# One of six weight chunks made in an earlier stage, and three conversions moved

## The chip, the cores and the metric

The kernel runs on the 8 cores of one Trainium2 chip. Each core takes 4 of the 32 sequences (256 tokens) and works alone; nothing is exchanged. The time is that of the slowest core, in device microseconds. A core has TensorE (PE in the profile: matrix products and transposes), VectorE (DVE), ScalarE (ACT), GpSimd (POOL), and SyncE (SP), which here issues loads. Each runs its own list of instructions in order and waits on semaphores. Results of TensorE land in PSUM; everything else lies in SBUF.

## What is computed

Two layers, each a cross-attention and a feed-forward network (FFN) with a residual sum around each. In the first attention keys, queries, values and the weights of the softmax are rounded to 8-bit levels; the first FFN has ternary weights w1, w2, w3. The last FFN has ternary weights by groups of 64, rounded in bf16:

```python
def ternary_quant(w_fp32, g=64):
    w = w_fp32.astype(bfloat16)
    w_g = w.reshape(-1, g)
    scale = clip(mean(abs(w_g), axis=-1), 1e-08, None)
    q = clip(round(w_g / scale), -1, 1)
    w_hat = (q * scale).reshape(w.shape)
    return w + stop_gradient(w_hat - w)

wq_gu = ternary_quant(w_gate_up)          # 2048 x 256
gate, up = split(x @ wq_gu.T, 2)
h = silu(gate) * up
out = rms_norm(h) @ ternary_quant(w_proj).T   # 256 x 1024
```

The sum `w + (w_hat - w)` is done literally, in bf16, so a chunk of weights goes through it too.

## The kernel before

Four stages follow each other, each a block in which every engine has its own list; a stage begins when all engines have ended the one before.

1. `l0_keys_values`: projects keys, queries and values of all 2048 context tokens, rounds them, turns them with TensorE. Keys are cut into three bf16 parts; the second and the third cut are GpSimd's (L538, L540, four groups). At the stage's end VectorE scales and rounds the values in SBUF (L633 to L642), moves turned key tiles from PSUM (L590, every other tile; ScalarE moves the others, L469), TensorE turns the rounded values, and VectorE (L646) and ScalarE (L526) move them to `v_int`. ScalarE also makes the ternary weights of the first FFN as int8 (`tern8`, tanh at L480).
2. `l0_attention`: 32 rows of work (16 heads, 2 token tiles), n = 0 to 31. TensorE makes scores, VectorE scales them and finds the least (L1077, the longest work of the stage), ScalarE takes the exponential, TensorE turns the bytes, ScalarE or VectorE moves them, GpSimd spreads them to bf16 (L1145), TensorE weighs the values. Between these spreadings, at fixed n, GpSimd's list had other work: the bias added to x at n = 4 (L1140), the conversion of `tern8` to bf16 `tern` at n = 8, 12 and 16 (L1137, one of three weights each), the mask of the second attention at n = 20. Before the loop GpSimd issues the load of all group weights (L658, L660).
3. `l0_project_ffn`: output projection, first FFN, and folding of weights for the second attention.
4. `l1_attention_ffn`: second attention (rotations L1793, scores, softmax), last FFN.

The group weights come in six chunks, n = 0 to 5, of 128 x 1024 numbers: four of gate and up, two of the projection. VectorE sums each group's absolute values (`group_sums`, L668) and makes scale and inverse (`group_scales`, three small steps). GpSimd then takes six steps for each chunk: divide (L688), clip to int8 (L689), back to bf16 (L690), scale (L697), subtract w (L710), add w (L711). TensorE turns the chunk (`turn_groups`, L726) and ScalarE moves it (`move_groups`).

Before the change GpSimd makes chunk 0 and the first three steps of chunk 1 at the start of stage 3, the rest of chunk 1 and three steps of chunk 2 at its end (behind the gain products of the FFN), and in stage 4 in this order: the rest of chunk 2, four steps of chunk 3, the softmax products of the first two sequences (L1779, each behind VectorE's sums), the rest of chunk 3, chunk 4, chunk 5. The last product of the kernel needs chunk 5.

Of the kernel before, what the change touches and what calls it, by code (L numbers as in the profile page):

```python
# [14 lines left out]
ALU = mybir.AluOpType  # L15
# [165 lines left out]
def start(k):  # L181
# [11 lines left out]
    k.wp = k.sb("wp", [P, KB, D])  # L193
    k.bias_p = k.sb("bias_p", [P, D])
# [4 lines left out]
        "start", "vec_steps pool_steps ident_ready later_loaded tern8_ready tern_ready")  # L199
    with nc.Block() as block:  # L200
# [30 lines left out]
NW = 3  # L231


def l0_keys_values(k):
# [78 lines left out]
    with nc.Block() as block:  # L313
# [215 lines left out]
        def _(pool):  # L529
# [125 lines left out]

def load_groups(k, pool):

    pool.dma_start(k.g_w[:, 0:4].rearrange("p a (b i) f -> p (a b) (i f)", b=1024 // D),  # L658
                   k.ins["L1_ffn_w_gate_up"].rearrange("(b p) n -> p b n", p=P)).then_inc(k.g_loaded, DMA)
    pool.dma_start(k.g_w[:, 4:6].rearrange("p a i f -> p a (i f)"),  # L660
                   k.ins["L1_ffn_w_proj"].rearrange("(a p) n -> p a n", p=P)).then_inc(k.g_loaded, DMA)


def group_sums(k, vec, first, end, to=None):

    some = slice(first, end)
    vec.wait_ge(k.g_loaded, 2 * DMA)
    vec.tensor_reduce(k.g_inv[:, some] if to is None else to, k.g_w[:, some], AX.X, ALU.add,  # L668
# [13 lines left out]

def ternary_groups(k, pool, n):

    hat, q8, w = k.g_hat[:], k.g_q8[:], k.g_w[:, n]
    link = pool_chain(k, pool)
    pool.wait_ge(k.g_scaled, n + 1)
    link(pool.tensor_tensor(hat, w, k.g_inv[:, n].unsqueeze(2).to_broadcast([P, NGR, GROUP]), ALU.mult))  # L688
    link(pool.tensor_scalar(q8, hat, 1.0, -1.0, ALU.min, ALU.max))  # L689
    link(pool.tensor_scalar(hat, q8, 1.0, 0.0, ALU.mult, ALU.add))  # L690
# [15 lines left out]
def detour(k, pool, n):  # L706

    hat, w = k.g_hat[:], k.g_w[:, n]
    link = pool_chain(k, pool)
    link(pool.tensor_tensor(hat, hat, w, ALU.subtract))  # L710
    pool.tensor_tensor(w, w, hat, ALU.add).then_inc(k.g_made, 1)  # L711
    pool.wait_ge(k.g_made, n + 1)
# [8 lines left out]
def turn_groups(k, pe, n, to):  # L721

    pe.wait_ge(k.g_made, n + 1)
    rows = flat(k.g_w[:, n])
# [16 lines left out]
def l1_begin(k):  # L741

    k.g_w = k.sb_later("g_w", [P, NR, NGR, GROUP], BF16)
    k.g_scale = k.sb_later("g_scale", [P, NR, NGR], BF16)
    k.g_inv = k.sb_later("g_inv", [P, NR, NGR])
# [18 lines left out]
    (k.g_loaded, k.g_summed, k.g_scaled, k.g_made, k.g_turned, k.g_moved) = k.sems(  # L764
        "g", "loaded summed scaled made turned moved")
# [186 lines left out]
def l0_attention(k):  # L952
# [62 lines left out]
    with nc.Block() as block:  # L1015
# [55 lines left out]
        def _(vec):  # L1071
# [26 lines left out]
            group_scales(k, vec, 0, 2)  # L1098
# [28 lines left out]
        def _(pool):  # L1127
# [30 lines left out]
def l0_project_ffn(k):  # L1158
# [73 lines left out]
    with nc.Block() as block:  # L1232
# [79 lines left out]
        def _(vec):  # L1312
# [43 lines left out]
            for t in range(NT):  # L1356
                for j in range(2):
# [48 lines left out]
        def _(pool):  # L1406
# [5 lines left out]
            make_groups(k, pool, 0)  # L1412
# [604 lines left out]
```

## Time and profile before

| | us |
|---|---|
| median of 3 runs (lowest to highest) | 260.98 (259.83 to 261.2) |
| the profiled execution | 259.02 |
| its span, by core | 255.1 to 257.2 |
| TensorE busy (share of the span) | 201.1 (78%) |
| VectorE busy | 210.3 (82%) |
| ScalarE busy | 175.7 (68%) |
| GpSimd busy | 164.9 (64%) |

Busy shares are averages over four stages with different limits, so they do not say which engine a change must relieve. The stages begin on the slowest core near 0, 67.6, 164.0 and 199.7 us. In the timelines every row is an instruction, or several alike in a run (x2): its start, its length (from the first start to the last end, waits for a resource inside the instruction included), what it writes and reads, and in brackets how long the engine stood without work before it and what ended that. The granted clock is the share of full rate that TensorE was given.

### The profile page before, as it was taken

The numbers are of one execution on the slowest core, as the hardware profiler recorded it, in microseconds if no ns is written. First come the engines' busy times: TensorE is split into PE (matmuls) and PEld (weight loads), VectorE is DVE, ScalarE is ACT, GpSimd is POOL, SyncE is SP. The second block draws the span as 40 slices with busy tenths as digits, with TensorE's granted clock in tenths as the row PEclk, the third lists the DMA queues.
The fourth block names the chain that finished last, engine by engine and source line by source line (L and its number), as shares of the span: only waits on it lengthen the run. The fifth ranks groups of instructions, "written<-read, shape, count | busy, mean of one in ns | idle before, by whom it ended". The sixth has DMA issues, their size and how long they took to land. (4 is left out here: it accounts for less than half of the span.)

```text
span 257.1 us, 4882 instructions; the slowest of 8 cores (255.1 to 257.2 us)
## 1 busy us (share of the span) xinstructions
PE 201.1 (78%) x1865; PEld 133.3 (52%) x1865; DVE 210.3 (82%) x455; ACT 175.7 (68%) x214; POOL 164.9 (64%) x116
## 2 busy tenths in 40 slices
PE   4589999847586877768667848866786999999795
PEld 3466666537153453434434436532464986764474
DVE  1758588896799999999998998496896599958765
ACT  3317878897698999999998996577877002565410
POOL 8004563630525779689798768799388975999700
PEclk9999999997978899999997999997998699999999
DMA  3999400000599970000000000200000000000001
GB/s 70 281 269 325 118 1 0 3 0 3 93 221 269 301 231 20 0 3 0 3 0 3 0 5 3 82 0 3 0 0 1 3 3 0 0 3 0 0 3 41
DMA packets 9908, 15.15 MB, mean 59 GB/s; under 512 B 1341, under 2 KB 7549, under 8 KB 9662
## 3 DMA queue, kind: packets, MB, share of 16 engines
q1 hardware_dynamic: 7550, 13.28, 17.6%
q0 software_dynamic: 2336, 1.57, 4.6%
q8 instruction: 15, 0.25, 0.4%
q14 instruction: 7, 0.06, 0.1%
HBM read 16.16 MB, written 0.26 MB: 64 GB/s over the span
## 5 line engine op out<-in xcount | busy, mean ns | idle before, releaser
L1077 DVE TENSOR_SCALAR_CACHE_REDUCE neg_scores<-ps_s,neg_q_step 128x1024 f32<-128x1024 f32 x64 | 80.0, 1274 | 4.0 <-PE ps_s L1024 4.0
L1145 POOL TENSOR_SCALAR probsT<-words 128x2048 bf16<-128x2048 uint8 x31 | 58.5, 1897 | 21.7 <-ACT words L1000 12.8
L1106 ACT ACTIVATE probs<-neg_scores,exp_bias 128x2048 uint8<-128x2048 f32 x32 | 63.8, 1996 | 3.0 <-DVE exp_bias L1082 2.9
L1024 PE MATMUL ps_s<-kT,qT 128*128 128x512 bf16 x128 | 37.6, 400 | 7.8 <-DVE neg_scores L1077 5.4
L1034 PE MATMUL ps_w<-ident,probs 128*128 128x128 bf16 x244 | 20.0, 228 | 16.1 <-DVE words L998 9.8
L1034 PEld LDWEIGHTS ps_w<-ident,probs 128*128 128x128 bf16 x244 | 15.7, 102 | 29.4 <-issue 26.2
L538 POOL TENSOR_TENSOR rest<-kf,parts 128x1024 f32<-128x1024 f32 x4 | 8.5, 2130 | 23.1 <-ACT parts L454 23.1
L1000 ACT ACTIVATE words<-ps_w 128x1024 uint16<-128x1024 uint16 x20 | 20.3, 1017 | 3.1 <-PE ps_w L1034 3.1
L354 PE MATMUL ps_k<-w_qkv,condT 128*128 128x256 f32 x64 | 18.1, 416 | 4.2 <-DMA condT<-in_condT 4.0
L1048 PE MATMUL ps_o<-v_int,probsT 128*128 128x16 bf16 x512 | 17.6, 170 | 4.2 <-POOL probsT L1145 2.3
L1024 PEld LDWEIGHTS ps_s<-kT,qT 128*128 128x128 bf16 x128 | 9.3, 99 | 21.4 <-DVE neg_scores L1077 15.6
L1048 PEld LDWEIGHTS ps_o<-v_int,probsT 128*128 128x128 bf16 x512 | 16.2, 97 | 4.8 <-POOL probsT L1145 2.6
L354 PEld LDWEIGHTS ps_k<-w_qkv,condT 128*128 128x128 f32 x64 | 12.0, 209 | 8.5 <-DMA w_qkv<-in_W_k 4.3
L697 POOL TENSOR_TENSOR g_hat<-g_hat,g_scale 128x1024 bf16<-128x1024 bf16 x6 | 11.4, 1896 | 5.6 <-DVE f_h L1378 4.7
L385 PE MATMUL ps_v<-condT,w_qkv 128*128 128x512 f32 x32 | 14.5, 596 | 0.0
L710 POOL TENSOR_TENSOR g_hat<-g_hat,g_w 128x1024 bf16<-128x1024 bf16 x6 | 12.9, 2158 | 0.4
L688 POOL TENSOR_TENSOR g_hat<-g_w,g_inv 128x1024 bf16<-128x1024 bf16 x6 | 11.5, 1911 | 2.6 <-POOLq L1015 2.2
L406 PE MATMUL ps_t<-ident,parts 128*128 128x128 bf16 x128 | 9.7, 241 | 4.2 <-DVE kT L590 2.6
L711 POOL TENSOR_TENSOR g_w<-g_w,g_hat 128x1024 bf16<-128x1024 bf16 x6 | 12.7, 2122 | 0.5
L540 POOL TENSOR_TENSOR parts<-rest,parts 128x1024 bf16<-128x1024 f32 x4 | 8.5, 2129 | 5.3 <-ACT parts L458 5.3
L406 PEld LDWEIGHTS ps_t<-ident,parts 128*128 128x128 bf16 x128 | 8.8, 110 | 5.6 <-DVE kT L590 3.0
L1592 ACT ACTIVATE a_ex<-a_sm 128x512 f32<-128x512 f32 x4 | 2.5, 626 | 12.2 <-DVE a_sm L1665 12.2
(329 smaller groups left out, 475.5 us busy)
## 6 DMA issues: line engine op xcount, KB each, us to landing
w_o<-in_W_oH SPq DMA_DIRECT2D x1, 2048.0 KB, 25.4
condT<-in_condT SPq DMA_DIRECT2D x3, 512.0 KB, 9.0
w<-in_L_ffn_w1T SPq DMA_DIRECT2D x1, 1024.0 KB, 12.8
w<-in_L_ffn_w2T SPq DMA_DIRECT2D x1, 1024.0 KB, 14.4
w<-in_L_ffn_w3T SPq DMA_DIRECT2D x1, 1024.0 KB, 17.8
g_w<-in_L_ffn_w_gate_up POOLq DMA_DIRECT2D x1, 1024.0 KB, 18.0
uqT<-in_W_uqT SPq DMA_DIRECT2D x1, 768.0 KB, 9.9
wqr<-in_W_qr_twice SPq DMA_DIRECT2D x1, 768.0 KB, 16.2
```

Source lines behind the costliest of these rows:

```text
L354: pe.matmul(ps_k[:, i, :], condT[:, b, tok], w[:, b, D:2 * D], start=(b == 0), stop=False)
L385: last = pe.matmul(ps_v[n % 2][:], w[:, b, 2 * D + c * P:2 * D + (c + 1) * P], condT[:, b, j * 512:(j + 1) * 512], start=(b == 0), stop=(b ...
L406: last = pe.transpose(ps_t[i % TURNED][:, a, :], rows[:, a, :], k.ident16[:])
L710: link(pool.tensor_tensor(hat, hat, w, ALU.subtract))
L711: pool.tensor_tensor(w, w, hat, ALU.add).then_inc(k.g_made, 1)
L1000: eng.activation(to, source, ACT.Copy).then_inc(words_by_act, 1)
L1024: last = pe.matmul(ps_s[m % SLOTS][:, j * 512:(j + 1) * 512], k.qT[:, t, h % 2, h // 2, :], k.kT[:, h // 2, cols], start=True, stop=True)
L1034: last = pe.transpose(to, rows[:, b * P:(b + 1) * P], k.ident16[:])
L1048: last = pe.matmul(k.ps_o[:, n * HD0:(n + 1) * HD0], probsT[:, n % BUFS, b, r, :], k.v_int[:, b, r, h * HD0:(h + 1) * HD0], start=(b + r = ...
L1077: vec.tensor_scalar(neg[:, n % NEGS, c * HALF:(c + 1) * HALF], ps_s[m % SLOTS][:], k.neg_q_step[:, t, h:h + 1], None, ALU.mult, ALU.min, a ...
L1106: act.activation(probs[:, n % BUFS, :], neg[:, n % NEGS, :], ACT.Exp, bias=bias[:, n % BUFS:n % BUFS + 1], scale=-1.0, accum_out=k.expsum[ ...
L1145: pool.tensor_scalar(probsT[:, n % BUFS], flat(words[:, n % WORD_BUFS]).bitcast(U8).rearrange("p (b n r) -> p b r n", r=2, n=P), 1.0, 0.0, ...
```

## The change

The first chunk has tiles of its own (`g_first`; `g_w` keeps the other five). Its load is issued by GpSimd in stage 1, behind the query rows and ahead of cuts 1 to 3; VectorE sums it at the end of stage 1 and makes its scale at the start of stage 2. GpSimd divides it before the attention's loop and takes the other steps at n = 4 (clip and back), 8 (scale), 12 (subtract) and 16 (add). The conversions of w1 and w2 to bf16 move behind the last cut in stage 1; that of w3, and the bias, move ahead of the attention's loop. In stage 3 GpSimd makes chunk 1 and three steps of chunk 2, then the rest of chunk 2; in stage 4 it begins with chunk 3. VectorE's sums of the chunks move on by one, and stage 4 has one sum fewer ahead of the softmax.

```diff
@@ start @@
+    k.g_first = k.sb("g_first", [P, NGR, GROUP], BF16)
+    k.g_scale = k.sb("g_scale", [P, NR, NGR], BF16)
+    k.g_inv = k.sb("g_inv", [P, NR, NGR])
...
+def ternary_to_bf16(k, pool, j):
+    pool.tensor_scalar(k.tern[:, j], k.tern8[:, j], 1.0, 0.0, ALU.mult, ALU.add).then_inc(k.tern_ready, 1)
@@ l0_keys_values, GpSimd @@
             ins.then_inc(q_rows_ready, 1)
+            load_first_groups(k, pool)
             for g in range(1, NG):
                 cut(g)
+            for j in range(2):
+                pool.wait_ge(k.tern8_ready, j + 1)
+                ternary_to_bf16(k, pool, j)
@@ l0_keys_values, VectorE @@
             for n in range(3):
                 vec.wait_ge(v_turned, n + 1)
                 vec.tensor_copy(flat(k.v_int[:, 2 * n:2 * n + 2]), v_banks[n])
+            group_sums(k, vec, 0, 1)
@@ helpers @@
+def group_rows(k, n):
+    return k.g_first[:] if n == 0 else k.g_w[:, n - 1]
+def load_first_groups(k, pool):
+    pool.dma_start(k.g_first[:].rearrange("p (b i) f -> p b (i f)", b=1024 // D),
+                   k.ins["L1_ffn_w_gate_up"].rearrange("(b p) n -> p b n", p=P)[:, 0:1024 // D]).then_inc(k.g_first_loaded, DMA)
 def load_groups(k, pool):
-    pool.dma_start(k.g_w[:, 0:4].rearrange("p a (b i) f -> p (a b) (i f)", b=1024 // D),
-                   k.ins["L1_ffn_w_gate_up"].rearrange("(b p) n -> p b n", p=P)).then_inc(k.g_loaded, DMA)
+    pool.dma_start(k.g_w[:, 0:3].rearrange("p a (b i) f -> p (a b) (i f)", b=1024 // D),
+                   k.ins["L1_ffn_w_gate_up"].rearrange("(b p) n -> p b n", p=P)[:, 1024 // D:]).then_inc(k.g_loaded, DMA)
...
 def group_sums(k, vec, first, end, to=None):
-    vec.wait_ge(k.g_loaded, 2 * DMA)
+    if first == 0:
+        vec.wait_ge(k.g_first_loaded, DMA)
+    else:
+        vec.wait_ge(k.g_loaded, 2 * DMA)
...
-def ternary_groups(k, pool, n):
+def divide_groups(k, pool, n):
     link = pool_chain(k, pool)
     pool.wait_ge(k.g_scaled, n + 1)
+    link(pool.tensor_tensor(k.g_hat[:], group_rows(k, n), k.g_inv[:, n].unsqueeze(2).to_broadcast([P, NGR, GROUP]), ALU.mult))
+def clip_groups(k, pool):
+    link = pool_chain(k, pool)
     link(pool.tensor_scalar(q8, hat, 1.0, -1.0, ALU.min, ALU.max))
     link(pool.tensor_scalar(hat, q8, 1.0, 0.0, ALU.mult, ALU.add))
...
@@ l0_attention, VectorE @@
+            group_scales(k, vec, 0, 1)
             for n in range(N0 + 3):
                 if n in (N0 + 1, N0 + 2):
-                    group_sums(k, vec, n - N0 - 1, n - N0)
+                    group_sums(k, vec, n - N0, n - N0 + 1)
...
-            group_scales(k, vec, 0, 2)
+            group_scales(k, vec, 1, 3)
@@ l0_attention, GpSimd @@
             prepare.clear(pool)
+            ternary_to_bf16(k, pool, 2)
+            pool.wait_ge(k.later_loaded, 2 * DMA)
+            pool.tensor_tensor(k.x[:], k.x[:], k.bias_p[:].unsqueeze(1).to_broadcast([P, NT, D]), ALU.add).then_inc(k.biased, 1)
+            divide_groups(k, pool, 0)
             for n in range(N0 - 1):
-                if n in (8, 12, 16):
-                    j = (n - 8) // 4
-                    pool.wait_ge(k.tern8_ready, NW)
-                    pool.tensor_scalar(k.tern[:, j], k.tern8[:, j], 1.0, 0.0, ALU.mult, ALU.add).then_inc(k.tern_ready, 1)
                 if n == 4:
-                    pool.wait_ge(k.later_loaded, 2 * DMA)
-                    pool.tensor_tensor(k.x[:], k.x[:], k.bias_p[:].unsqueeze(1).to_broadcast([P, NT, D]), ALU.add).then_inc(k.biased, 1)
+                    clip_groups(k, pool)
+                if n == 8:
+                    scale_groups(k, pool, 0)
+                if n == 12:
+                    subtract_groups(k, pool, 0)
+                if n == 16:
+                    add_groups(k, pool, 0)
@@ l0_project_ffn, VectorE and GpSimd @@
-                        group_sums(k, vec, 2, 3, to=ps_sums)
-                        group_scales(k, vec, 2, 3, sums=ps_sums)
+                        group_sums(k, vec, 3, 4, to=ps_sums)
+                        group_scales(k, vec, 3, 4, sums=ps_sums)
...
-            make_groups(k, pool, 0)
-            ternary_groups(k, pool, 1)
+            make_groups(k, pool, 1)
+            ternary_groups(k, pool, 2)
...
             pool.wait_ge(h16_ready, NT)
-            scale_groups(k, pool, 1)
-            detour(k, pool, 1)
-            ternary_groups(k, pool, 2)
+            scale_groups(k, pool, 2)
+            detour(k, pool, 2)
@@ l1_attention_ffn, VectorE and GpSimd @@
-            group_sums(k, vec, 3, 4, to=ps_sums[0])
-            rope(0)
-            rope(1)
-            group_scales(k, vec, 3, 4, sums=ps_sums[0])
-            rope(2)
-            rope(3)
-            group_sums(k, vec, 4, 5, to=ps_sums[1])
-            group_scales(k, vec, 4, 5, sums=ps_sums[1])
+            for n in range(G):
+                rope(n)
+            group_sums(k, vec, 4, 5, to=ps_sums)
+            group_scales(k, vec, 4, 5, sums=ps_sums)
...
-            scale_groups(k, pool, 2)
-            detour(k, pool, 2)
             round_groups(k, pool, 3)
```

## Rows read from the trace of the kernel before

**Rows 1.** The first line of the page: span, and the spans of all cores.

```profile
span 257.1 us, 4882 instructions; the slowest of 8 cores (255.1 to 257.2 us)
```

**Rows 2.** The chain that ended last: start us, us, engine, tile, line.

```profile
216.23 1.04 POOL a_probs L1779
...
243.20 0.61 PE ps_as L726 x8
```

**Rows 3.** Timeline of GpSimd, 192 to 215: start us, us, operation, [idle before <-releaser].

```profile
192.78 2.12 POOL L711 TENSOR_TENSOR g_w<-g_w,g_hat 128x1024 bf16<-128x1024 bf16 x1
...
198.09 1.04 POOL L690 TENSOR_SCALAR g_hat<-g_q 128x1024 bf16<-128x1024 int8 x1
...
214.31 1.04 POOL L1779 TENSOR_TENSOR a_probs<-a_ex,a_total 128x512 f32<-128x512 f32 x1 [2.17 <-DVE a_total L1670]
```

**Rows 4.** Timelines of ScalarE and TensorE at the same boundary.

```profile
197.29 1.05 ACT L734 ACTIVATE wguT<-ps_o 128x1024 bf16<-128x1024 bf16 x1
...
199.66 5.43 PE L1793 MATMUL ps_aq<-qc,wqr 96*128 96x128 f32 x32 [1.80 <-PEq L1232]
```

**Rows 5.** TensorE by half microseconds: stretch, length, busy, granted clock, DMA.

```profile
201.00:201.50 0.50, 0.50 (x5) 0.53 0.00 0
...
204.00:204.50 0.50, 0.50 (x5) 0.55 0.00 0
```

**Rows 6.** TensorE on core 7: its timeline, and the same table by other stretches.

```profile
198.47 6.65 PE L1793 MATMUL ps_aq<-qc,wqr 96*128 96x128 f32 x32 [1.80 <-PEq L1232]
...
196.00:198.00 2.00, 0.59 (x2) 0.90 0.01 4
```

**Rows 7.** Timeline of VectorE, first stage.

```profile
39.24 1.67 DVE L605 TENSOR_TENSOR w_ratio<-w_plus,w_minus 128x3 f32<-128x3 f32 x1
...
47.98 1.29 DVE L590 COPY kT<-ps_t 128x1024 bf16<-128x1024 bf16 x2
...
56.26 0.68 DVE L633 TENSOR_SCALAR v_step<-vmax 128x2 f32<-128x2 f32 x1
...
57.18 1.29 DVE L636 TENSOR_SCALAR vT<-vT,vinv 128x2048 f32<-128x2048 f32 x1
...
61.58 1.22 DVE L642 TENSOR_SCALAR vT<-vT 128x2048 bf16<-128x2048 f32 x1
...
65.54 0.68 DVE L646 COPY v_int<-ps_k 128x1024 bf16<-128x1024 bf16 x1
```

**Rows 8.** Timeline of GpSimd, first stage, and one conversion in the attention.

```profile
38.75 2.13 POOL L540 TENSOR_TENSOR parts<-rest,parts 128x1024 bf16<-128x1024 f32 x1 [1.76 <-ACT parts L458]
...
47.56 2.13 POOL L540 TENSOR_TENSOR parts<-rest,parts 128x1024 bf16<-128x1024 f32 x1 [1.17 <-ACT parts L458]
...
54.79 2.13 POOL L540 TENSOR_TENSOR parts<-rest,parts 128x1024 bf16<-128x1024 f32 x1 [1.17 <-ACT parts L458]
...
99.21 1.90 POOL L1137 TENSOR_SCALAR tern<-tern 128x2048 bf16<-128x2048 int8 x1
```

**Rows 9.** Timelines of ScalarE and TensorE, end of the first stage.

```profile
60.33 3.09 PE L406 MATMUL ps_t<-ident,parts 128*128 128x128 bf16 x32 [0.59 <-ACT kT L469]
...
66.28 1.02 ACT L526 ACTIVATE v_int<-ps_k 128x1024 bf16<-128x1024 bf16 x1
...
67.59 1.46 PE L1024 MATMUL ps_s<-kT,qT 128*128 128x512 bf16 x6 [1.80 <-PEq L313]
```

**Rows 10.** Timelines of VectorE and GpSimd: the attention's start, and a group sum.

```profile
68.22 1.28 DVE L1077 TENSOR_SCALAR_CACHE_REDUCE neg_scores<-ps_s,neg_q_step 128x1024 f32<-128x1024 f32 x1 [2.00 <-PE ps_s L1024]
...
77.69 1.90 POOL L1145 TENSOR_SCALAR probsT<-words 128x2048 bf16<-128x2048 uint8 x1 [6.17 <-ACT words L1000]
...
178.88 1.22 DVE L668 TENSOR_REDUCE ps_ft<-g_w 128x16 f32<-128x1024 bf16 x1
```

**Rows 11.** Timelines of TensorE and VectorE behind the mask, inside the attention.

```profile
138.04 0.56 PE L1048 MATMUL ps_o<-v_int,probsT 128*128 128x16 bf16 x16 [1.96 <-POOL probsT L1145]
...
139.08 1.28 DVE L1077 TENSOR_SCALAR_CACHE_REDUCE neg_scores<-ps_s,neg_q_step 128x1024 f32<-128x1024 f32 x1 [0.52 <-PE ps_s L1024]
```

More of the change, by code:

```diff
@@ L199, in start @@
         "start", "vec_steps pool_steps ident_ready later_loaded tern8_ready tern_ready")
+    (k.g_first_loaded, k.g_loaded, k.g_summed, k.g_scaled, k.g_made, k.g_turned, k.g_moved) = k.sems(
+        "g", "first_loaded loaded summed scaled made turned moved")
     with nc.Block() as block:
@@ L653 @@
 NGR = 1024 // GROUP
+def group_rows(k, n):
[3 more added lines that the diff above has]
+                   k.ins["L1_ffn_w_gate_up"].rearrange("(b p) n -> p b n", p=P)[:, 0:1024 // D]).then_inc(k.g_first_loaded, DMA)
 def load_groups(k, pool):
[L658 to L660 removed]
+    pool.dma_start(k.g_w[:, 0:3].rearrange("p a (b i) f -> p (a b) (i f)", b=1024 // D),
+                   k.ins["L1_ffn_w_gate_up"].rearrange("(b p) n -> p b n", p=P)[:, 1024 // D:]).then_inc(k.g_loaded, DMA)
+    pool.dma_start(k.g_w[:, 3:5].rearrange("p a i f -> p a (i f)"),
                    k.ins["L1_ffn_w_proj"].rearrange("(a p) n -> p a n", p=P)).then_inc(k.g_loaded, DMA)
@@ L666, in group_sums @@
     some = slice(first, end)
-    vec.wait_ge(k.g_loaded, 2 * DMA)
-    vec.tensor_reduce(k.g_inv[:, some] if to is None else to, k.g_w[:, some], AX.X, ALU.add,
+    if first == 0:
+        vec.wait_ge(k.g_first_loaded, DMA)
+    else:
+        vec.wait_ge(k.g_loaded, 2 * DMA)
+    vec.tensor_reduce(k.g_inv[:, some] if to is None else to, group_rows(k, first).unsqueeze(1), AX.X, ALU.add,
                       apply_absolute_value=True).then_inc(k.g_summed, end - first)
@@ L680, in group_scales, with ternary_groups @@
     vec.reciprocal(k.g_inv[:, some], k.g_scale[:, some]).then_inc(k.g_scaled, end - first)
-def ternary_groups(k, pool, n):
-    hat, q8, w = k.g_hat[:], k.g_q8[:], k.g_w[:, n]
+def divide_groups(k, pool, n):
     link = pool_chain(k, pool)
     pool.wait_ge(k.g_scaled, n + 1)
-    link(pool.tensor_tensor(hat, w, k.g_inv[:, n].unsqueeze(2).to_broadcast([P, NGR, GROUP]), ALU.mult))
+    link(pool.tensor_tensor(k.g_hat[:], group_rows(k, n), k.g_inv[:, n].unsqueeze(2).to_broadcast([P, NGR, GROUP]), ALU.mult))
+def clip_groups(k, pool):
+    hat, q8 = k.g_hat[:], k.g_q8[:]
+    link = pool_chain(k, pool)
     link(pool.tensor_scalar(q8, hat, 1.0, -1.0, ALU.min, ALU.max))
     link(pool.tensor_scalar(hat, q8, 1.0, 0.0, ALU.mult, ALU.add))
+def ternary_groups(k, pool, n):
+    divide_groups(k, pool, n)
+    clip_groups(k, pool)
 def scale_groups(k, pool, n):
@@ L706, in detour, with subtract_groups, add_groups @@
 def detour(k, pool, n):
-    hat, w = k.g_hat[:], k.g_w[:, n]
+    subtract_groups(k, pool, n)
+    add_groups(k, pool, n)
+def subtract_groups(k, pool, n):
     link = pool_chain(k, pool)
-    link(pool.tensor_tensor(hat, hat, w, ALU.subtract))
-    pool.tensor_tensor(w, w, hat, ALU.add).then_inc(k.g_made, 1)
+    link(pool.tensor_tensor(k.g_hat[:], k.g_hat[:], group_rows(k, n), ALU.subtract))
+def add_groups(k, pool, n):
+    w = group_rows(k, n)
+    pool.tensor_tensor(w, w, k.g_hat[:], ALU.add).then_inc(k.g_made, 1)
     pool.wait_ge(k.g_made, n + 1)
@@ L723, in turn_groups @@
     pe.wait_ge(k.g_made, n + 1)
-    rows = flat(k.g_w[:, n])
+    rows = flat(group_rows(k, n))
     for b in range(8):
@@ L741, in l1_begin @@
 def l1_begin(k):
-    k.g_w = k.sb_later("g_w", [P, NR, NGR, GROUP], BF16)
-    k.g_scale = k.sb_later("g_scale", [P, NR, NGR], BF16)
-    k.g_inv = k.sb_later("g_inv", [P, NR, NGR])
+    k.g_w = k.sb_later("g_w", [P, NR - 1, NGR, GROUP], BF16)
     k.g_q8 = k.sb_later("g_q8", [P, NGR, GROUP], I8)
@@ L763, in l1_begin @@
     k.wqk = k.sb_later("wqk", [P, HP, QC], scope=k.folding)
-    (k.g_loaded, k.g_summed, k.g_scaled, k.g_made, k.g_turned, k.g_moved) = k.sems(
-        "g", "loaded summed scaled made turned moved")
     k.biased, k.query_loaded, k.qk_loaded, k.qk_made, k.qk_moved, k.vo_loaded, k.vo_made, k.vo_moved, k.kk_made, k.kk_moved, k.kk_by_vec = k.sems(
@@ L1479, in _ @@
             fold_keys(k, pe, 0, ps_kk[KEYS_TO[0]])
-            pe.wait_ge(k.g_scaled, 3)
+            pe.wait_ge(k.g_scaled, 4)
             fold_keys(k, pe, 1, ps_kk[KEYS_TO[1]])
@@ L1552, in l1_attention_ffn @@
     totals = [total[:, 0], total[:, 1]] + [bank[:, HP:2 * HP] for bank in flat_s[2:]]
-    ps_sums = [flat(ps_x[:])[:, j * NGR:(j + 1) * NGR].unsqueeze(1) for j in range(2)]
+    ps_sums = flat(ps_x[:])[:, 0:NGR].unsqueeze(1)
     ps_last_sums = flat_s[2][:, 2 * HP:2 * HP + NGR].unsqueeze(1)
```

1 line of the change is left out of this document (added).

## The prediction

> **What bounds the kernel now.** I read the chain of waits first, then the timeline of each engine at the three places that the change touches, then the granted clock there. The chain [rows 2] runs at its end through GpSimd: from the second softmax product (L1779, 216.23) straight through the chunks 3, 4 and 5 of the last FFN's weights, to TensorE's transposes of chunk 5 at 243.20. So GpSimd looks like the engine to relieve, and making one chunk earlier takes six steps of 1.0 to 2.1 us, such as L690 and L711 [rows 3], some 10 us, out of the late stages. But ahead of the first softmax product (L1779, 214.31) GpSimd already sat idle for 2.17 us, waiting for VectorE's sums [rows 3]. The products of the softmax, not the work before them, start the last run of chunks. And the run itself (rest of chunk 3, chunks 4 and 5) is the same length before and after. Ten microseconds less work ahead of that wait only makes the wait longer.
>
> What the last stage does owe to GpSimd is its start. Every stage ends when its last engine does. Before, the FFN stage ends with GpSimd's L690 at 198.09 + 1.04 = 199.13; ScalarE, the last of the others, at 197.29 + 1.05 = 198.34 [rows 3, 4]. TensorE starts the next stage at 199.66 after 1.80 us without work [rows 4]. From 201.0 to 204.4 its granted clock is 0.5, the lower of the two levels, 1.2 GHz [rows 5]: 3.4 us at half the rate, so 1.7 us lost, and the eight rotations, the scores and VectorE's sums of the softmax all stand behind it.
>
> **The change part by part.**
>
> *Last stage starts earlier: -1.0 us.* With chunk 0 gone, GpSimd's part of the FFN stage ends with the detour of chunk 2, where that of chunk 1 ended: 192.78 + 2.12 = 194.90 [rows 3]. ScalarE at 198.34 is late next. From a last ScalarE instruction to TensorE's restart the first stage shows 66.28 + 1.02 = 67.30 to 67.59, 0.29 us [rows 9]; so the restart comes at 198.63 instead of 199.66. The rest of the last stage moves with it: GpSimd's chunk 3 now fits ahead of the softmax with more idle time, and VectorE loses one group sum that lay beside TensorE's rotations. That sum I cost at nothing, since rotations cover it; it can only help.
>
> *The clock at that start: between 0 and -1.7 us, I take -0.3.* The gap ahead of the rotations falls from 1.80 to 0.77 us. The trace has no gap just like it. On core 6 the level fell after the gap of 1.80. On core 7 it fell inside the gap: a mean of 0.90 over 196 to 198 is 0.4 us at the lower level, so it fell at 197.6, with 0.9 us of the gap (198.47 - 1.80 = 196.67) past, and the rotations last 6.65 us [rows 6] instead of 5.43 [rows 4]. A fall is thus possible at 0.77 too, on some cores. All cores lie within 2.1 us [rows 1] and the time is that of the slowest, so one late core that falls keeps nearly all of the loss. Hence a value near the row of core 7, far from the full gain.
>
> *Conversions at the end of the first stage: between 0 and +3.7 us, I take +2.1.* This is the term that decides. The two conversions of ternary weights (1.90 us each [rows 8]) stood in the attention, where VectorE works from PSUM. Now they start when GpSimd's last cut ends, 54.79 + 2.13 = 56.92, and run beside VectorE's rounding of the values (L636, L639, L642), which reads and writes SBUF. What then happens two rows show. L633, a scaling of two numbers per partition, starts at 56.26 and takes 0.68 us; it ends at 56.94, 0.02 after GpSimd's L540. L605, a product of three numbers per partition, takes 1.67 us from 39.24 and ends at 40.91; GpSimd's L540 ends at 40.88 [rows 7, 8]. Both waited inside the instruction for GpSimd to finish. The copies from PSUM (L590, two in 1.29 us at 47.98) ran beside another L540 without such a loss.
>
> So: conversion 0 runs 56.92 to 58.82. L636, which wants to start at 57.18, ends near 60.0 instead of 58.47 (1.29 us behind the conversion, less the 0.1 by which VectorE's instructions overlap). Conversion 1, kept off by L636, runs 60.0 to 61.9. The copy from PSUM goes on, but L639, ready at 60.6, waits until 61.9 and ends at 63.05 (it is as long as L642, 1.22). Two copies of some 0.6, then L642 to 65.5 instead of 62.80: 2.7 us late. TensorE turns the rounded values only then. In the trace it was still turning keys until 60.33 + 3.09 = 63.42 [rows 9], 0.6 after L642's end; those are now done sooner, so 0.6 of the delay is absorbed, and the three copies of turned values end at 68.3 instead of 65.54 + 0.68 = 66.22 [rows 7]. The new group sum (1.22 [rows 10]) comes behind them, to 69.4. ScalarE's last copy ended the stage at 67.30 [rows 9] and depends on the same turned values; it moves by 2.1 at most, to 69.4. So the stage ends 2.1 us later. Ends: if the conversions do not block, only the group sum is left, 66.2 + 1.2 = 67.4, so +0.1, and nothing if a wait I do not see covers it. If GpSimd is served first each time, L633 itself waits for both conversions, until 60.7, and everything is 3.7 late; with 0.6 absorbed that is +3.1, without it +3.7.
>
> In both rows GpSimd works with two inputs; a conversion has one, and the trace has no case of that. I take it like L540, the nearest row.
>
> By the Trainium skill (SBUF — State Buffer, "Who interferes with whom") GpSimd shares its pair of SBUF ports with VectorE, and an instruction of either that needs the pair holds it to its end, whichever came first, while the other stands still; scalings from SBUF to SBUF are among those that need it. The two rows agree, with 0.02 and 0.03 us from GpSimd's end to VectorE's. By that rule a conversion with one input blocks as well, which gives the sum below; without it the term would be +0.1 and the time 259.9.
>
> *Small terms: +0.1 us.* The first chunk's load is issued on GpSimd's queue ahead of three cuts. Each cut waits for ScalarE anyway (1.76 us at 38.75 [rows 8]), which hides the issue; without that cover it would cost its issue time, under 1 us. Its sum is needed only at the stage's end. The three small scaling steps that VectorE does at the attention's start stand where it waits for the first scores, 68.22 after TensorE's 67.59 [rows 9, 10]; they take about as long as that wait, so +0.1, at most +0.6 without the cover. GpSimd's 6.17 us without work before the first spreading at 77.69 [rows 10] take in the third conversion (1.90), the bias and chunk 0's first step (each no longer than L711's 2.12 [rows 3]): 6.1 at most, and only GpSimd's own loop is queued behind. In the loop four steps replace four: at n = 4 two like L690 (2.1 together) stand for the bias, at n = 8, 12 and 16 one of up to 2.12 for 1.90. How much the loop bears is seen at the mask, its longest insert: TensorE waits 1.96 us for GpSimd, and VectorE, which bounds the stage, only 0.52 [rows 11]. I take 0; the bounds are 0 and +0.5. A gain there is excluded, since VectorE hardly waits in the loop.
>
> **Sum.** -1.0 - 0.3 + 2.1 + 0.1 = +0.9 us. The profiled execution took 259.0 (span 257.1 and 1.9 around it), so 259.9 on its scale; it lies 2.0 below the median of the three runs, 260.98, and on that I put the sum: 261.9 us, 0.3% above.
>
> **The rivals.**
> 1. *The clock stays up on every late core.* Then -1.7 replaces -0.3: 260.98 + 0.9 - 1.4 = 260.5. For it: the gap is less than half. Against: core 7's early fall.
> 2. *The conversions do not block VectorE.* +0.1 for +2.1: 259.9, and 258.5 if the clock holds too. For it: no row has a one-input GpSimd operation in this role. Against: L633 and L605, the latter on three numbers per partition.
> 3. *Slower: GpSimd keeps VectorE out through both conversions.* The place is L633, which waits at 56.92 when conversion 0 is ready to start. If GpSimd goes straight on, +3.1 for +2.1: 262.9. It decides at the handover, when both engines stand ready; for it, GpSimd's queue is full there; against it, VectorE has been waiting 0.66 us by then.
> 4. *The loop stalls VectorE* by up to 0.5 and the clock with it: 262.4 or more. The mask speaks against it.
>
> **How the numbers follow.** Forecast 0.56, rival 1 0.15, rival 2 0.13, rival 3 0.12, rival 4 0.04. The predicted time is 261.9. From 259.8 to 262.8 lie the forecast (its own range is 261.2 to 262.7), rival 1, three quarters of rival 2 and half of rivals 3 and 4: some 0.85 less the forecast's own tails, 0.8. Half a per cent, 1.3 us, is about what a measurement of this kernel can tell from no change: 259.7 to 262.3. Faster: half of rival 2 and a little of rival 1, 0.08. Slower: most of rival 3, a fifth of the forecast, half of rival 4, 0.24. Within: 0.68.
>
> **What would show it.** In the changed trace L636 or L639 should last well over 1.3 us, with its end just after a conversion's; the first stage should end near 69.4. GpSimd's idle time ahead of the first softmax product should grow from 2.17 to some 8 us. The gap ahead of the rotations should be near 0.8 us, with the granted clock at 0.5 on some cores and not on others. The forecast is wrong if L636 to L642 keep their lengths, or if the first stage ends well past 70, or if the attention's VectorE shows waits at n = 4 to 16 that were not there.

## The result and the profile after

The changed kernel takes 262.51 us at the median (20 runs, 260.93 to 276.41), the kernel before 261.02 beside it (20 runs, 258.97 to 265.30). The ratio is 1.0076, with a 95% interval of 1.0051 to 1.0102: some 2.0 us slower. It leaves out executions in which the cores of one die ran at a lower clock, and those over 1.5% above the fastest of their kernel; what the second limit does to the figure is shown below, where the kernel before is run unchanged. The forecast was 261.9 and "no change"; the time lies in its range, the verdict it gave does not hold.

The profiled execution took 261.79. Its page begins (span, then the busy time of each engine):

```profile
span 260.0 us, 4862 instructions; the slowest of 8 cores (255.4 to 260.0 us)
PE 201.5 (77%) x1845; PEld 133.4 (51%) x1865; DVE 212.8 (82%) x455; ACT 176.1 (68%) x214; POOL 166.7 (64%) x117
```

The slowest core is now core 4, 2.1 us behind the next; before, the cores lay closer [rows 1]. Busy times say little. Four points of each core's timeline cut the span into stages. They are the same instructions before and after: VectorE's `v_step` (L633, now L647), its first and last scaling of scores (L1077, now L1123), TensorE's first rotation (L1793, now L1838). Means over the eight cores of the profiled executions, in us:

| | up to v_step | v_step to first scaling | first to last scaling | last scaling to rotations | rotations to end | span |
|---|---|---|---|---|---|---|
| before | 54.86 | 11.65 | 87.70 | 44.51 | 57.64 | 256.35 |
| after | 54.96 | 14.97 | 87.59 | 43.68 | 56.25 | 257.45 |
| difference | +0.10 | **+3.32** | -0.10 | -0.83 | -1.38 | +1.10 |

The loss stands in the first stage's end, which is where the forecast put it. The timeline of VectorE there, on core 4 (start us, us, instruction, idle time before it), answers to [rows 7]:

```profile
54.87 0.69 DVE L647 TENSOR_SCALAR v_step<-vmax 128x2 f32<-128x2 f32 x1
...
55.80 2.69 DVE L650 TENSOR_SCALAR vT<-vT,vinv 128x2048 f32<-128x2048 f32 x1
58.41 0.67 DVE L604 COPY kT<-ps_t 128x1024 bf16<-128x1024 bf16 x1
59.00 2.31 DVE L653 TENSOR_SCALAR vT<-vT 128x2048 bf16<-128x2048 f32 x1
61.23 1.27 DVE L604 COPY kT<-ps_t 128x1024 bf16<-128x1024 bf16 x2
62.43 1.21 DVE L656 TENSOR_SCALAR vT<-vT 128x2048 bf16<-128x2048 f32 x1
...
67.75 1.21 DVE L697 TENSOR_REDUCE g_inv<-g_first 128x16 f32<-128x1024 bf16 x1
...
69.91 1.28 DVE L1123 TENSOR_SCALAR_CACHE_REDUCE neg_scores<-ps_s,neg_q_step 128x1024 f32<-128x1024 f32 x1
```

GpSimd on the same core, the row of the two conversions:

```profile
55.51 4.73 POOL L241 TENSOR_SCALAR tern<-tern 128x2048 bf16<-128x2048 int8 x2
```

L650 was 1.29 us long and is 2.69; L653, 1.22 where nothing disturbs it (first experiment below), is 2.31. Two conversions are 3.8 us by themselves and here 4.73: GpSimd, too, waits once. The order is the one of the forecast, conversion, rounding, conversion, rounding: 55.51 + 1.90 = 57.41, then 1.1 us to L650's end at 58.49, then 1.75 to the second conversion's end at 60.24, then 1.07 to L653's end at 61.31.

What follows on TensorE the forecast did not have. TensorE on core 4, then core 6 by stretches (stretch, length, busy time and matmuls, granted clock, DMA):

```profile
59.13 1.15 PE L416 MATMUL ps_t<-ident,parts 128*128 128x128 bf16 x16 [3.24 <-DVE kT L604]
61.96 2.74 PE L416 MATMUL ps_t<-ident,parts 128*128 128x128 bf16 x24 [1.68 <-DVE kT L604]
64.50 1.91 PE L428 MATMUL ps_v<-ident,vT 128*128 128x128 bf16 x16
```

```profile
56.00:59.00 3.00, 0.64 (x12) 1.00 0.00 0
...
60.00:61.00 1.00, 0.00 (x0) 0.50 0.00 0
61.00:66.00 5.00, 4.81 (x46) 0.51 0.01 3
```

The copy that frees TensorE's next bank stands behind the stretched L650 on VectorE, so TensorE stands still for 3.24 us. Then its clock is granted at half, for 6.8 us and on all eight cores, while it turns keys and values. Before, it fell there on five cores, for 3.4 us.

The last stage answers to [rows 3, 4]; TensorE, ScalarE and GpSimd on core 4:

```profile
203.91 4.03 PE L1838 MATMUL ps_aq<-qc,wqr 96*128 96x128 f32 x32 [0.95 <-PEq L1284]
```

```profile
202.56 1.05 ACT L784 ACTIVATE wguT<-ps_o 128x1024 bf16<-128x1024 bf16 x1
```

```profile
198.04 2.12 POOL L761 TENSOR_TENSOR g_w<-g_w,g_hat 128x1024 bf16<-128x1024 bf16 x1
...
217.16 1.05 POOL L1824 TENSOR_TENSOR a_probs<-a_ex,a_total 128x512 f32<-128x512 f32 x1 [7.13 <-DVE a_total L1721]
```

The gap ahead of the rotations is 0.95 us instead of 1.80, on every core, and on seven of eight the clock stays up: 56.1 us from there to the end, 57.5 on core 0, 57.5 to 58.7 before. GpSimd now idles 7.13 us ahead of the softmax product instead of 2.17.

Core 4 lost time in one place more. From its last scaling to the rotations it takes 46.3 us, the seven others 43.0 to 44.1. Its TensorE by stretches:

```profile
158.00:162.00 4.00, 3.38 (x54) 0.62 0.00 0
162.00:166.00 4.00, 3.77 (x32) 0.50 0.01 4
166.00:170.00 4.00, 3.29 (x54) 0.50 0.22 71
170.00:174.00 4.00, 4.00 (x15) 0.67 0.20 60
```

From 159.0 to 172.6 it runs at the lower level; elsewhere the fall at the attention's end lasts 3.4 us. One such core is enough to set the time.

### The profile page after: what moved, and what is told of

Same layout as the page of the kernel before. It is cut to its first block and busy times, and to the rows that moved or that the text cites. A ratio compares the mean times of both kernels' runs of the same rounds, so it can differ in the third digit from the quotient of the medians.

```text
span 260.0 us, 4862 instructions; the slowest of 8 cores (255.4 to 260.0 us)
## 1 busy us (share of the span) xinstructions
PE 201.5 (77%) x1845; PEld 133.4 (51%) x1865; DVE 212.8 (82%) x455; ACT 176.1 (68%) x214; POOL 166.7 (64%) x117
## 3 DMA queue, kind: packets, MB, share of 16 engines
q0 software_dynamic: 2352, 1.57, 5.3%
## 5 line engine op out<-in xcount | busy, mean ns | idle before, releaser
L1123 DVE TENSOR_SCALAR_CACHE_REDUCE neg_scores<-ps_s,neg_q_step 128x1024 f32<-128x1024 f32 x64 | 80.1, 1275 | 1.2 <-PE ps_s L1070 1.2
L1070 PE MATMUL ps_s<-kT,qT 128*128 128x512 bf16 x114 | 34.1, 396 | 7.8 <-DVE neg_scores L1123 4.8
L1080 PE MATMUL ps_w<-ident,probs 128*128 128x128 bf16 x244 | 19.3, 223 | 16.0 <-DVE words L1044 10.4
L1080 PEld LDWEIGHTS ps_w<-ident,probs 128*128 128x128 bf16 x244 | 14.9, 99 | 28.8 <-issue 25.9
L364 PE MATMUL ps_k<-w_qkv,condT 128*128 128x256 f32 x64 | 18.9, 431 | 4.8 <-DMA condT<-in_condT 4.6
L716 POOL TENSOR_TENSOR g_hat<-g_w,g_inv 128x1024 bf16<-128x1024 bf16 x5 | 9.6, 1915 | 8.6 <-POOLq L1061 4.6
L587 DVE TENSOR_REDUCE ps_small<-ps_k 128x64 f32<-128x1024 f32 x4 | 4.9, 1229 | 8.6 <-PE ps_k L351 8.6
L755 POOL TENSOR_TENSOR g_hat<-g_hat,g_w 128x1024 bf16<-128x1024 bf16 x5 | 10.8, 2167 | 0.3
L761 POOL TENSOR_TENSOR g_w<-g_w,g_hat 128x1024 bf16<-128x1024 bf16 x5 | 10.6, 2124 | 0.4
```

The source lines that it names most:

```text
L364: pe.matmul(ps_k[:, i, :], condT[:, b, tok], w[:, b, D:2 * D], start=(b == 0), stop=False)
L755: link(pool.tensor_tensor(k.g_hat[:], k.g_hat[:], group_rows(k, n), ALU.subtract))
L761: pool.tensor_tensor(w, w, k.g_hat[:], ALU.add).then_inc(k.g_made, 1)
L1070: last = pe.matmul(ps_s[m % SLOTS][:, j * 512:(j + 1) * 512], k.qT[:, t, h % 2, h // 2, :], k.kT[:, h // 2, cols], start=True, stop=True)
L1080: last = pe.transpose(to, rows[:, b * P:(b + 1) * P], k.ident16[:])
L1123: vec.tensor_scalar(neg[:, n % NEGS, c * HALF:(c + 1) * HALF], ps_s[m % SLOTS][:], k.neg_q_step[:, t, h:h + 1], None, ALU.mult, ALU.min, a ...
```

## The experiments

Three theories stood against each other. A: the conversions keep VectorE out of SBUF. B: the group sum and the new steps in the attention cost the time. C: the slowest core's long fall at the attention's end is the loss. Ratios are to the kernel before on the same chip; "stage" is v_step to the first scaling, mean over the cores of the profiled execution, as in the table above.

**Conversions behind the rounding.**

```diff
+            pool.wait_ge(v16_ready, KB)
             for j in range(2):
                 pool.wait_ge(k.tern8_ready, j + 1)
                 ternary_to_bf16(k, pool, j)
```

> The changed kernel, with one wait more: GpSimd starts its two conversions at the first stage's end only when VectorE has rounded both halves of the values. Theory A (the conversions keep VectorE out of SBUF while it rounds, TensorE then stands still for 3.2 us and its clock falls on every core): the two roundings are back at 1.2 to 1.3 us, from v_step to the first scaling of scores it is 12.0 to 13.0 us on the mean of the cores instead of 15.0 (before: 11.65), and the time is 2 to 3 below the changed kernel, 259.5 to 260.5, or 0.6 to 1.5 us below the kernel before. Theory B (the loss comes from the group sum ahead of the attention and from the new steps within it): the roundings may shorten, but the time stays within 0.7 of 262.5. Theory C (the loss is the slowest core's long fall of the clock at the attention's end, whatever the first stage does): the stage shortens, the time stays above 261.5.

259.20 us, ratio 0.9961 (0.9923 to 0.9998). VectorE and GpSimd:

```profile
56.44 1.29 DVE L651 TENSOR_SCALAR vT<-vT,vinv 128x2048 f32<-128x2048 f32 x1
...
58.25 1.22 DVE L654 TENSOR_SCALAR vT<-vT 128x2048 bf16<-128x2048 f32 x1
```

```profile
62.55 3.75 POOL L241 TENSOR_SCALAR tern<-tern 128x2048 bf16<-128x2048 int8 x2 [6.37 <-DVE vT L657]
```

All lengths are back, the stage is 12.45 us, and the changed kernel's loss becomes a gain. The same work in the same stage, 7 us later: theory B falls, and theory C as the account of the whole loss.

**Conversions back in the attention's loop.** The loop over `range(2)` is dropped in the first stage; in the attention:

```diff
+                if n in (6, 10):
+                    j = (n - 6) // 4
+                    pool.wait_ge(k.tern8_ready, j + 1)
+                    ternary_to_bf16(k, pool, j)
                 if n == 4:
                     clip_groups(k, pool)
```

> The changed kernel with the two conversions taken out of the first stage and put into the attention's loop at n = 6 and 10, beside its other steps. Theory A: the first stage is free of the lock, 11.7 to 12.7 us from v_step to the first scaling of scores; the loop takes six inserts instead of four without a loss (attention as long as before, 87.7 from first to last scaling of scores on the mean of cores); time 259 to 260.2. Theory B: the loop now has two inserts more and loses 0.5 us or more on top, time 262.5 or above. Theory C: above 261.5.

259.04, ratio 0.9953 (0.9920 to 0.9985), stage 12.05. First to last scaling is 87.80 (87.59 to 87.70 above): six inserts cost the loop 0.2 at most.

**The conversions alone**, on the kernel before:

```diff
             for g in range(1, NG):
                 cut(g)
+            for j in range(2):
+                pool.wait_ge(k.tern8_ready, j + 1)
+                pool.tensor_scalar(k.tern[:, j], k.tern8[:, j], 1.0, 0.0, ALU.mult, ALU.add).then_inc(k.tern_ready, 1)
...
-                if n in (8, 12, 16):
+                if n == 16:
```

> The kernel before with one part of the change alone: conversions 0 and 1 stand at the first stage's end, behind GpSimd's last cut; everything else is as before. Theory A: the rounding steps last 2.3 to 2.7 us, TensorE's wait behind them is some 3.2 us, the clock falls on every core there, and the stage from v_step to the first scaling of scores is 14.0 to 15.0 us instead of 11.65; time 2.3 to 3.3 above the kernel before, 263.3 to 264.3. Theory B: no more than 0.7 above it.

266.52, ratio 1.0228 (1.0173 to 1.0282). The stage is 14.74 us as expected, the two roundings are 2.69 and 2.31 again. The time is 2 us above what was expected. On three cores (0, 1, 5) the clock fell for 13.7 us at the attention's end and the piece up to the rotations took 47.3 to 47.4 instead of 44.0 to 44.6; the mean span over the cores is 259.76, the slowest core 263.8. So the sign and the stage are shown; the rest is the slowest core, and theory C holds for that part.

**TensorE kept busy while it waits**, on the changed kernel:

```diff
+                if i in (15, 17):
+                    pe.wait_ge(vT_ready, KB * NV)
+                    keep_warm(pe, ps_v[0][:, 0:P], k.ident16[:], k.ident16[:], 44 if i == 15 else 24)
                 if i >= TURNED:
```

> The changed kernel with 44 and 24 small matmuls of TensorE into a free bank ahead of the two tiles for which it waits on VectorE, so that it does not stand still there; the waits stay as long. It splits the first stage's loss into the lock itself and the lower clock that follows TensorE's idle time. If the clock makes up about 1 us of the 3.3 (my estimate: VectorE's last rounding ends 2.2 us later than before, the first scaling of scores 3.3), the stage falls from 15.0 to 13.8 to 14.3 us and the time to 261.3 to 261.8; the granted clock stays at 1 over TensorE's last turns of the stage. If the clock costs nothing there, the stage stays at 14.8 or more and the time at 262.5.

261.97, ratio 1.0026 (0.9989 to 1.0064). VectorE's roundings stay at 2.69 and 2.31. TensorE on core 2:

```profile
56.31 2.62 PE L998 MATMUL ps_v<-ident 128*128 128x128 bf16 x44
59.72 1.07 PE L419 MATMUL ps_t<-ident,parts 128*128 128x128 bf16 x16 [0.79 <-DVE kT L607]
```

```profile
60.00:66.00 6.00, 5.36 (x94) 1.00 0.01 3
```

```profile
62.54 1.51 PE L419 MATMUL ps_t<-ident,parts 128*128 128x128 bf16 x24 [0.42 <-DVE kT L607]
64.28 1.07 PE L431 MATMUL ps_v<-ident,vT 128*128 128x128 bf16 x16 [0.22 <-DVE vT L659]
```

The clock stays up, the turning of the values (L431) now waits for VectorE's last rounding and no longer for keys, and the stage is 13.43 us on the six cores whose clock was not low for most of the execution (cores 4 and 5 are left out). So 14.97 - 13.43 = 1.5 us of the changed kernel's stage is clock, more than I had expected; the time lies 0.2 above its expected range.

**The kernel before, unchanged.**

> The kernel before itself, unchanged, for what single executions of it look like on every core (spans, granted clock, one more trace). The mean over the cores of the changed kernel's span rose by 1.1 us between the two profiled executions, the span of the slowest by 2.8. If the slowest core is a matter of where TensorE's clock falls on it, also in the kernel before (theory A), then the kernel before has mean spans of 256 to 256.5 and slowest cores of 258.5 to 259.5 on average, and some of its executions have one core well above the others as the changed kernel's core 4. If the long fall at the attention's end is something that the change brought (theory C), the slowest cores of the kernel before stay within 1 us of the mean.

Ratio 0.9987 (0.9951 to 1.0023). Mean spans are 256.4 us and the slowest core 258.4 on average over the 6 executions that enter the ratio; the runs of before beside the other experiments give 256.3 to 256.7 and 258.3 to 259.0. The traced execution is not one of the six. Its core 4 takes 262.0, with the same long fall:

```profile
158.00:162.00 4.00, 3.77 (x29) 0.50 0.01 4
162.00:166.00 4.00, 3.29 (x53) 0.50 0.14 50
```

So the long fall is no work of the change. The changed kernel's mean span is 257.50 (16 runs), its slowest core 260.58: the mean is 0.8 to 1.2 up, the distance from mean to slowest 3.1 instead of 2.0 to 2.3.

Most of that growth lies in which executions are counted. One late core such as this one, in a few cases two, puts an execution of the kernel before at 262.6 to 266.5 us, over 1.5% above its fastest and so out of the ratio (20 executions, this traced one among them); the changed kernel's traced execution, with the same long fall on core 4, is 261.79 and in. Counting every execution in which no two cores had a granted clock below 0.9, the kernel before (87, in this run and beside the other experiments) has a mean span of 256.60 and a slowest core of 259.48, the changed kernel (16) 257.46 and 260.64. The distance is then 2.9 against 3.2, the mean 0.9 up and the mean of the times 1.2 up (261.31 to 262.46).

**The FFN stage's end made late again**, on the version with the conversions in the loop:

```diff
             scale_groups(k, pool, 2)
             detour(k, pool, 2)
+            ternary_groups(k, pool, 2)
```

> The version with the conversions in the loop, with GpSimd's three steps of one chunk (product, clip, back to bf16; 4.2 us) done once more at the FFN stage's end into scratch, so that GpSimd ends that stage as late as in the kernel before. It prices the last stage's start alone. If the gap ahead of TensorE's rotations decides whether its clock falls (1.8 us: it falls on nearly every core, 0.8 us: on few), the rotations start about 1.0 later and the last stage is 57.5 us from them instead of 56.1 to 56.4: the time is 2.0 to 2.5 above that version. By the forecast's own terms (1.0 for the start and 0.3 for the clock) it is 1.3 above.

262.57 at the median of all runs, ratio 1.0002 (0.9967 to 1.0038): 0.5% or 1.3 us above that version by the ratios, 1.8 by the mean spans (255.06 to 256.82); counting executions as above, 2.3 by the mean spans (254.97 to 257.27) and 3.4 by the times. Expected was 2.0 to 2.5, or 1.3 by the forecast's terms. By the time alone this does not decide. The traces do: the gap is 1.96 to 1.98 us on seven cores, and the last stage takes 57.4 to 60.8 on each of them; on core 4, with 1.08, it takes 56.1.

**Each conversion in four quarters**, on the changed kernel:

```diff
+    n = FF * KB // 4
+    for q in range(4):
+        part = slice(q * n, (q + 1) * n)
+        ins = pool.tensor_scalar(k.tern[:, j, part], k.tern8[:, j, part], 1.0, 0.0, ALU.mult, ALU.add)
+    ins.then_inc(k.tern_ready, 1)
```

> The changed kernel with each of the two conversions cut into four instructions of a quarter of the columns; the amount of work at the first stage's end is the same. If an instruction of GpSimd holds VectorE off until its own end and no longer (theory A), the roundings wait for at most one quarter, about 0.5 us: they last 1.8 us or less each, TensorE's wait behind them drops under 2.5 us, the first stage gets 0.8 to 2 us shorter than in the changed kernel (15.0), and the time is 0.8 to 2 below it. If the two engines only share a rate, or GpSimd keeps its turn from one instruction to the next, nothing changes: the roundings last 2.3 us or more and the time is within 0.5 of the changed kernel.

259.51, ratio 0.9954 (0.9923 to 0.9984). VectorE, GpSimd and TensorE on the slowest core:

```profile
57.34 1.40 DVE L654 TENSOR_SCALAR vT<-vT,vinv 128x2048 f32<-128x2048 f32 x1
...
59.26 1.61 DVE L657 TENSOR_SCALAR vT<-vT 128x2048 bf16<-128x2048 f32 x1
...
62.06 1.53 DVE L660 TENSOR_SCALAR vT<-vT 128x2048 bf16<-128x2048 f32 x1
```

```profile
57.05 7.59 POOL L244 TENSOR_SCALAR tern<-tern 128x512 bf16<-128x512 int8 x8
```

```profile
59.39 0.62 PE L420 MATMUL ps_t<-ident,parts 128*128 128x128 bf16 x8 [1.97 <-DVE kT L608]
```

This is the sharpest of the runs. GpSimd does the same work, is at it longer (7.59 us for 4.73) and still overlaps all three roundings, but these wait 0.1 to 0.4 us each instead of 1.4 and 1.1. GpSimd's 7.59 is about the eight quarters (3.8, as long as two whole conversions by themselves) and the three undisturbed roundings (1.29 + 1.22 + 1.21) laid end to end, 7.5. The stage is 12.59, the time 1.2% lower than the changed kernel's, more than expected. VectorE waits for an instruction of GpSimd, not for its work. By the Trainium skill (SBUF — State Buffer, "Who interferes with whom") an instruction of either that needs the ports they share holds them to its end; these rows agree, 2.69 against 1.40 us for the same rounding.

**Warm matmuls at the attention's end**, on the version with the conversions in the loop:

```diff
                 if n == N0:
+                    pe.wait_ge(scaled, 2 * N0 - 2)
+                    keep_warm(pe, ps_s[1][:, 512:1024], k.ident16[:], k.kT[:, 0, 0:512], 6)
                     pe.wait_ge(scaled, 2 * N0)
```

> The version with the conversions in the loop, with six matmuls of TensorE into a free bank ahead of its wait for the last scalings of scores (where it stands still for 2.2 us at the attention's end). If the slowest core is mostly one whose clock stays low from there on (theory C's part that is left), the falls at 154 to 161 us get fewer and none lasts longer than 3.5 us, the piece from the last scaling to the rotations falls from 43.5 to 42.3 to 43 on the mean of the cores and is above 45 on none, and the time is 0.5 to 1.5 below that version. If that clock does not set the time, it stays within 0.4 of it.

259.12, ratio 0.9945 (0.9917 to 0.9972). The falls at 154 to 161 us are gone on all eight cores and no core is above 44.5 up to the rotations; the mean of that piece is 43.40, not below 43; on cores 0 and 2, with 44.4, the clock falls twice later in the stage. The time is the same within the intervals: a miss.

**Warm matmuls ahead of the rotations**, on the kernel before, at the end of TensorE's list in the FFN stage:

```diff
             last.then_inc(qc_turned, 1)
+            keep_warm(pe, ps_h[1][:, 0], k.ident16[:], k.tern[:, 0, 0:512], 6)
```

> The kernel before with one addition: at the FFN stage's end TensorE does six matmuls of 512 columns into a free bank, while GpSimd finishes. The stage ends when it did, the rotations start when they did; only TensorE's time without work ahead of them falls from 1.8 us to well under 1. It prices the clock term of the last stage by itself. If idle time ahead of the rotations is what lowers the clock there, the falls at 197 to 203 us go on most cores, the last stage takes 56.0 to 56.3 us from the rotations on instead of 57.5, and the time is 1.0 to 1.5 below the kernel before, 0.4 to 0.6%. By the forecast's term for an incomplete gap it is 0.3. If the clock falls there for another reason, nothing changes.

258.66, ratio 0.9950 (0.9920 to 0.9980). TensorE:

```profile
198.39 1.46 PE L949 MATMUL ps_fh<-tern,ident 128*128 128x512 bf16 x6
200.14 3.99 PE L1794 MATMUL ps_aq<-qc,wqr 96*128 96x128 f32 x32 [0.30 <-PEq L1232]
```

The 32 rotations take 3.99 us instead of 5.43 [rows 4], and the last stage 56.04 instead of 57.64 on the mean. One line gives the clock's share of that stage, with no weights moved.

**All of it.** The version with the conversions in the loop and the attention's-end matmuls, and beside these:

```diff
+                if i == 15:
+                    pe.wait_ge(vT_ready, KB * NV)
+                    keep_warm(pe, ps_v[0][:, 0:P], k.ident16[:], k.ident16[:], 24)
                 if i >= TURNED:
...
             last.then_inc(qc_turned, 1)
+            keep_warm(pe, ps_h[1][:, 0], k.ident16[:], k.tern[:, 0, 0:512], 3)
```

> The version with the conversions in the loop and warm matmuls at the attention's end, with warm matmuls at two more places: 24 small ones ahead of the first-stage tile for which TensorE waits 1.9 us, and three ahead of the rotations. If the clock still costs there, the first stage falls from 12.2 to 11.0 to 11.7 us on the mean of the cores, the last is 56.0 to 56.3 on every core instead of 56.6 on the mean, and the mean span is 0.6 to 1.5 below 254.3; the time 258.0 to 258.7. If the places left set the slowest core, the time stays within 0.4 of 259.1.

256.20, ratio 0.9849 (0.9803 to 0.9895), lower than expected; stage 11.22, last stage 56.09. Then the kernel before with the same three places (six matmuls for three at the last), and that version again beside it:

> The kernel before with the same three warm places (first stage, attention's end, and six matmuls ahead of the rotations), and nothing of the change. Against the version with the conversions in the loop and the same warm places it prices what the early chunk is worth by itself once TensorE's clock holds in both. If the rotations still start 1.0 us earlier with the chunk made early, this kernel is 0.8 to 1.3 above that version (257.0 to 257.5), in its trace in the piece from the last scaling of scores to the rotations (43.8 to 44.2 instead of 42.9). If the change's gain came from the clock alone, the two are within 0.4.

> The version with the conversions in the loop and three warm places, once more beside the kernel before with the same warm places: the same times as its first run, 0.983 to 0.987 of the kernel before.

257.75, ratio 0.9884 (0.9849 to 0.9919), against 256.88, ratio 0.9858 (0.9824 to 0.9891). The intervals overlap, so the ratios alone do not tell the two apart; by the traces the piece up to the rotations is 44.47 against 42.88, the stage 10.92 against 11.27. So most of the gain is TensorE's clock, and the early chunk is worth about 0.9 us on top once its side effects are away (257.75 against 256.88, mean spans 254.00 against 253.14).

Over thirteen traced executions (all but that of the experiment with TensorE kept busy in the first stage) the gap ahead of the rotations sorts the cores; "fell" is a last stage longer than 57 us:

| gap, us | cores | fell |
|---|---|---|
| 1.78 to 1.98 | 28 | 26 |
| 0.79 to 1.08 | 44 | 14 |
| 0.30 to 0.51 | 32 | 0 |

The long gap was also put back by itself (the FFN stage's end made late again), and the short one made by itself, on the kernel before (warm matmuls ahead of the rotations). A fall inside the middle group, on core 3 of the first experiment's kernel; its 32 rotations take 7.07 us:

```profile
199.29 7.07 PE L1839 MATMUL ps_aq<-qc,wqr 96*128 96x128 f32 x32 [0.95 <-PEq L1285]
```

## Why the prediction was right or wrong

- *Last stage starts earlier, -1.0: right.* The piece from the last scaling to the rotations is 0.83 shorter on the mean, 1.22 on the seven cores other than core 4 (43.29 on their mean). GpSimd no longer ends the stage (on core 4 it is done at 198.04 + 2.12 = 200.16); ScalarE does, as forecast (its L784 ends at 202.56 + 1.05 = 203.61, and TensorE starts at 203.91).
- *The conversions block VectorE, +2.1: right in mechanism and size.* Quartering them shows the mechanism. With the clock up on both sides the stage is 13.43 (waits kept, TensorE busy) against 10.92 (before, all warm): 2.5 us, where the forecast had 2.1 for the lock with the group sum behind it. The group sum and the three scaling steps, told apart by 11.24 (mean of the two all-warm runs) against 10.92, are 0.3 of that, so the lock is 2.2. Rival 2 falls; rival 3 too, since the second conversion let L650 through.
- *What the first stage's sum left out: TensorE's clock.* This is the step that failed: "In the trace it was still turning keys until 60.33 + 3.09 = 63.42 ...; those are now done sooner, so 0.6 of the delay is absorbed". They were done later. The copy queued behind L650 starved TensorE for 3.24 us and it turned the rest at half clock. Counted from v_step, on the mean of the cores, VectorE's last rounding ends at 8.79 instead of 6.58 (2.2 later, forecast 2.7), and TensorE begins to turn the values at 9.65 instead of 6.85: 2.8 later, where the forecast's 2.7 less 0.6 is 2.1. With TensorE kept busy the rounding ends at 8.76, as late, and the turning begins at 8.81. Over the whole stage the clock costs 14.97 - 13.43 = 1.5 after and 11.65 - 10.92 = 0.7 before: +0.8 that the sum did not have. The rows for it were in the forecast's own hands. It saw the clock fall behind a gap of 1.80 us in the last stage, and made a longer gap in the first; and the 32 turns of keys that it read as 3.09 us [rows 9] are themselves in part at the lower level, as 24 of them take 1.51 where the clock stays up.
- *Small terms, +0.1.* The three scaling steps that this was for measure 0.3 together with the group sum, too little to matter. *The loop, 0: right*, 87.59 against 87.70; rival 4 falls.
- *The clock at the last stage's start, -0.3: mis-sized on the other side.* In the profiled pair it gave -1.38 on the mean, close to rival 1. "One late core that falls keeps nearly all of the loss" holds only if a late core falls; at a gap of 0.95 about a third do, and core 4 was late for another reason.
- *From a sum to the slowest core.* The steps give -1.0 - 0.3 + 2.1 + 0.1 = +0.9, the measured mean over the cores +1.10 in the traces and 0.8 to 1.2 in many runs. Two errors of opposite sign (3.3 for 2.2 in the first stage, -1.4 for -0.3 in the last) nearly cancel, so that the sum came out near is luck. By the ratio the time moved by 2.0, since among the executions that enter it the distance from the mean to the slowest core is 3.1 instead of 2.0 to 2.3; counted with the executions in which single cores are late it moved by 1.2, just inside the 1.3 that the forecast called no change, and that distance by 0.3. The forecast had no term for the late core: it put a sum worked out on one core straight onto the slowest of eight.

## What to carry to other kernels

Before moving a GpSimd step from SBUF to SBUF, look at what VectorE does there: put it where VectorE works from PSUM, let it wait until VectorE has done its SBUF steps, or cut it into short instructions; quartering alone turned +0.8% into -0.5% here. Follow a stretched instruction to the engine that it starves, and price TensorE's clock after the gap as well as the gap: a few matmuls into a free bank at three such places were worth 1.2%, more than the change's own idea. Where the time is that of the slowest of eight cores, look at the mean over the cores for the effect and at the slowest for what the time will say, and see that executions with a late core are counted in both kernels or in neither.

## What was not expected of the hardware

- TensorE's fall behind a gap is a matter of odds that change fast with its length: 26 of 28 cores at 1.8 to 2.0 us, 14 of 44 at 0.8 to 1.1, none of 32 at 0.3 to 0.5.
- At the attention's end the clock can stay at the lower level for 13.7 us on one core while others fall for 3.4, in both kernels, and costs that core about 3 us. In the fourteen traces the moment of the fall sorts them without exception: 38 falls that began up to 1.28 us after the end of the last scaling of scores lasted 3.4 us, 8 that began 1.29 to 1.57 after it lasted 13.7, and 14 that began 2.0 to 2.5 after it lasted 3.4 again. What places the moment is not shown. With six matmuls in the gap ahead of it no core showed the long fall (0 of 32, in the four executions traced with them; 8 of 80 without).
- Of the 6 such cores with a gap of 1.8 to 2.0 us ahead of the rotations, 4 then took 60.8 us for the last stage, with a second long fall (10.2 us); both that had a gap of 0.95 took 56.1. So a late core of the kernel before is later than one of the changed kernel.
- Eight quarter conversions among VectorE's roundings stretched GpSimd's part from 4.73 to 7.59 us and shortened the stage by 2.38: the engines took turns, one instruction at a time.
